# Graph convolution, then block attention on eight cores: the small graph's steps woven into the weighted products, with a new order on every queue of the tail

## The diff under test

The edit reorders every queue of the tail and touches one instruction form:

- the small tiles' four natural items are loaded and reduced first, the large tiles' two last, with indices to match;
- POOL does all four `keys_low` in one block, begun when the last `own` item has been converted, and `power` for the small tiles only behind that block; ACT's `rows_hi` copies stand ahead of the exponentials for it;
- PE's last `own_second` stands ahead of the last scores; the small graph's steps stand behind rounds 1, 2, 3, 5 and 6 of the weighted products, where they stood behind 3, 5, 6 and after them; both `keep_busy` groups go;
- ACT's outside exponentials stand behind the splits that they shared a place with;
- DVE does the small graph's degrees, residual and statistics ahead of the first `probs_lo`, and ends with the large graph where it ended with the small; `results` is cut into two functions;
- `normalise` uses a three-operand form, whose second tensor is the deviation broadcast along the row.

```diff
-    NATURAL = [(0, 1), (1, 1), (2, 0), (2, 1), (3, 0), (3, 1)]
+    NATURAL = [(2, 0), (2, 1), (3, 0), (3, 1), (0, 1), (1, 1)]
...
                 sp.wait_ge(fin_ready, QT)
+                sp.dma_start(out[QT:2 * QT].rearrange("t p f -> p t f"), fin[:, QT:2 * QT, :]).then_inc(stored, 16)
+                sp.wait_ge(fin_ready, 2 * QT)
                 sp.dma_start(out[0:QT].rearrange("t p f -> p t f"), fin[:, 0:QT, :]).then_inc(stored, 16)
...
                 mask_blocks()
-                pool.wait_ge(kT_lo_ready, KT * DG)
-                keys_low(0)
-                keys_low(1)
+                pool.wait_ge(own_ready, GROUPS)
+                for r in range(DG):
+                    keys_low(r)
                 power(xmean, rstd, DT, DT + QT, var_ready, DT + QT, rstd_ready)
-                keys_low(2)
-                keys_low(3)
+                pool.wait_ge(rstd_ready, DG + 1)
+                mask_own(QT)
                 pool.wait_ge(sn_hi_ready, 1)
...
                 own_second(DG + 2)
+                own_second(DG + 3)
                 keys_and_scores(DG - 1)
-                own_second(DG + 3)
...
                     weighted_keys(i)
                     if i + PT < 2 * DG:
                         transpose_probs(i + PT)
-                    if i == 3:
+                    if i == 1:
                         small_transposes()
-                    if i == 5:
+                    if i == 2:
                         pe.wait_ge(sT_lo_ready, 1)
                         query_products(OWN_BANK, (sT_hi, sT_lo), st_ps)
+                    if i == 3:
+                        small_scores()
+                    if i == 5:
+                        small_probs()
                     if i == 6:
-                        small_scores()
-                small_probs()
-                keep_busy(PT_BANK[2], tT_hi[:, 0, 0:P], tT_hi[:, 0, :], 8)
+                        small_weighted()
+                pe.wait_ge(su_lo_ready, 1)
+                values(OWN_BANK, (suT_hi, suT_lo), so_ps)
                 pe.wait_ge(u_lo_ready, 1)
                 values(O_BANK, (uT_hi, uT_lo), o_ps)
-                small_weighted()
-                keep_busy(PT_BANK[2], tT_hi[:, 0, 0:P], tT_hi[:, 0, :], 8)
-                pe.wait_ge(su_lo_ready, 1)
-                values(OWN_BANK, (suT_hi, suT_lo), so_ps)
...
                 keys_hi(DG - 1)
-                rows_hi(1)
+                for r in range(1, DG):
+                    rows_hi(r)
...
                     if i == 5:
+                        hi(sT_hi[:], ...)
+                        nc.scalar.copy(sn[:, :, 0:F], xk[:, DT:DT + QT, :]).then_inc(sn_hi_ready, 1)
                         exp_outside(0)
+                    if i == 6:
+                        queries_hi(OWN_BANK, stT_hi, st_ps, st_hi_ready)
+                        exp_outside(1)
                 exp_outside(2)
                 small_exps()
-                hi(uT_hi[:], ...)
                 hi(spT_hi[:], ...)
                 exp_outside(3)
-                part_weights(0, slice(0, QT))
+                act.wait_ge(out_step, 2)
+                nc.scalar.activation(zweight[:], zweight[:], ACT.Exp, scale=2 * NEG).then_inc(out_weights, 1)
+                part_weights(0, slice(QT, 2 * QT))
                 hi(suT_hi[:], ...)
+                hi(uT_hi[:], ...)
                 exp_outside(4)
                 exp_outside(5)
+                part_weights(1, slice(0, QT))
...
-                        ts(xk[:, t, :], xk[:, t, :], xmean[:, t, 0:1], rstd[:, t:t + 1], ALU.subtract, ALU.mult).then_inc(done, 1)
+                        stt(xk[:, t, :], xk[:, t, :], xmean[:, t, 0:1], rstd[:, t:t + 1].to_broadcast((P, F)),
+                            ALU.subtract, ALU.mult).then_inc(done, 1)
```

More of the change, by code:

```diff
@@ L589, in _ @@
                 pool.wait_ge(sn_lo_ready, 1)
-                mask_own(QT)
                 mask_own(QT + 1)
-                for part in range(2):
-                    power(fmean, frstd, QT * part, QT * (part + 1), fvar_ready, QT * (part + 1), frstd_ready)
+                power(fmean, frstd, QT, 2 * QT, fvar_ready, QT, frstd_ready)
+                power(fmean, frstd, 0, QT, fvar_ready, 2 * QT, frstd_ready)
             with pool.Else():
@@ L1370, in results, with statistics @@
                             ALU.mult, ALU.add).then_inc(step, 1)
-                def statistics(tiles, step):
+                def statistics(tiles, step, done):
                     for i in tiles:
@@ L1375, in statistics @@
                         nc.vector.bn_stats(fstats[:, i, :], res[:, i, :]).then_inc(fstats_ready, 1)
-                    for i in tiles:
-                        dve.wait_ge(fstats_ready, i + 1)
+                    for k, i in enumerate(tiles):
+                        dve.wait_ge(fstats_ready, done + k + 1)
                         nc.vector.bn_aggr(fmean[:, i, :], fstats[:, i, :]).then_inc(fvar_ready, 1)
@@ L1460, in _ @@
                 residuals(range(DT, DT + QT), lambda t: ps[:, OWN_BANK, (t - DT) * F:(t - DT + 1) * F])
+                probs_lo(0)
+                probs_lo(1)
+                dve.wait_ge(const_ps, 1)
+                ts(cst[:, large], consts_dense, wcols[:, 4:5], None, ALU.add).then_inc(const_ready, 1)
+                normalise(range(DT, DT + QT), DG + 1, own_normed)
                 probs_lo(2)
+                outside_natural(0)
                 probs_lo(3)
-                normalise(range(DT, DT + QT), DG + 1, own_normed)
                 probs_lo(4)
-                outside(NATURALS[0], 0, *NATURAL[0])
                 probs_lo(5)
+                lo(sT_lo[:], ps[:, OWN_BANK, :].rearrange("p (k w) -> p k w", k=KT), sT_hi[:], sT_hi_ready, 1, sT_lo_ready)
+                outside_natural(1)
                 probs_lo(6)
+                queries_lo(OWN_BANK, stT_lo, stT_hi, st_hi_ready, st_lo_ready)
+                outside_natural(2)
                 probs_lo(7)
[L1469 to L1473, removed]
                 dve.wait_ge(ss_ps, 1)
@@ L1498, in _ @@
-                dve.wait_ge(vectors_ready, 1)
-                results(range(0, QT), O_BANK, lambda i: xk[:, i, :], o_ps, res_step)
-                statistics(range(0, QT), res_step)
-                outside_small(3)
-                outside_small_weights()
-                merge_shifts(small)
-                finish(0, range(QT))
-                outside_small_sums()
-                dve.wait_ge(out_step, 5)
-                dve.wait_ge(sprobs, QT)
-                merge_sums(1, small, out_sum[:, small])
@@ L1509, in _ @@
-                results(range(QT, 2 * QT), OWN_BANK, lambda i: xk[:, DT + i - QT, :], so_ps, sres_step)
-                statistics(range(QT, 2 * QT), sres_step)
-                finish(1, range(QT, 2 * QT))
+                lo(suT_lo[:], ps[:, OWN_BANK, :].rearrange("p (k w) -> p k w", k=KT), suT_hi[:], su_hi_ready, 1, su_lo_ready)
+                outside_small_sums()
+                dve.wait_ge(sprobs, QT)
+                merge_sums(0, small, out_sum[:, small])
+                lo(uT_lo[:], ps[:, U_BANK, :].rearrange("p (k w) -> p k w", k=KT), uT_hi[:], u_hi_ready, 1, u_lo_ready)
@@ new lines, in _ @@
+                outside_natural(5)
+                outside_large()
+                merge_shifts(large)
+                dve.wait_ge(vectors_ready, 1)
+                results_bias(range(QT, 2 * QT), lambda i: xk[:, DT + i - QT, :], sres_step)
+                results(range(QT, 2 * QT), OWN_BANK, so_ps, sres_step)
+                statistics(range(QT, 2 * QT), sres_step, 0)
+                dve.wait_ge(max_step, 2)
+                dve.wait_ge(outside_done, 3 * QT)
+                merge_sums(1, large, zpart[:, 2 * QT:])
@@ L1512, in _ @@
+                results_bias(range(0, QT), lambda i: xk[:, i, :], res_step)
+                finish(0, range(QT, 2 * QT))
+                results(range(0, QT), O_BANK, o_ps, res_step)
+                statistics(range(0, QT), res_step, QT)
+                finish(1, range(0, QT))
             with dve.Else():
```

57 lines of the change are left out of this document (21 added, 36 removed).

## What the kernel has to compute

```python
def _L0_gnn_ref(input_features, adj, W, b):
    A = (adj != 0).astype(input_features.dtype)
    hidden = input_features @ W + b
    deg = jnp.sum(A, axis=0)
    return A @ hidden / deg[:, None]
def _L1_gnn_ref(x, b, edge_encoding, ptr, Wq, bq, Wk, bk, Wv, bv):
    ...
    a = jnp.where(mask, query @ key.T * scale, 0.0)
    scores = (a + b + edge_encoding) * jnp.where(mask, 1.0, -1000000.0)
    softmax = jax.nn.softmax(scores, axis=-1) * mask
    return softmax @ value
x = _layernorm(x + _L0_gnn_ref(x, adj, L0_gnn_W, L0_gnn_b), axis=-1)
x = _layernorm(x + _L1_gnn_ref(x, adj, adj, ...), axis=-1)
```

## Where the time went without the edit

| | us |
|---|---|
| median of 3 runs | 269.76 |
| their range | 269.56 to 270.39 |
| the profiled execution, own time | 271.26 |
| its span on the slowest core (core 4) | 269.5 |
| spans of the eight cores | 263.2 to 269.5 |
| DVE, last instruction begins | 265.94 |

### Its profile

How to read it: one execution, slowest core, us unless ns; L and a number is a source line. 1 busy time by engine, 2 the same in 40 slices (tenths; PEclk the granted TensorE clock), 3 DMA queues, 4 the chain that set the end, 5 groups by cost and what they waited for, 6 DMA issues and landing times.

```text
span 269.5 us, 4570 instructions; the slowest of 8 cores (263.2 to 269.5 us)
## 1 busy us (share of the span) xinstructions
PE 233.0 (86%) x1758; PEld 225.6 (84%) x1758; DVE 163.9 (61%) x296; ACT 147.2 (55%) x377; POOL 51.8 (19%) x56
## 2 busy tenths in 40 slices
PE   7899979999999999999599999979888995479600
PEld 7899979999999999999599997979787895479600
DVE  2369893456431663333478877487686887646984
ACT  2357538908793583598773493435512773532630
POOL 1049997000000000000003300030034261200011
PEclk9979999999989999999799999999999999956855
DMA  6999989999999989999999999999999980400011
GB/s 144 330 317 332 333 263 296 331 337 343 338 345 341 333 272 288 319 330 342 350 337 306 350 325 354 341 344 290 221 319 244 326 308 23 156 0 0 6 44 43
DMA packets 14343, 71.55 MB, mean 266 GB/s; under 512 B 1382, under 2 KB 4714, under 8 KB 7274
## 3 DMA queue, kind: packets, MB, share of 16 engines
q1 hardware_dynamic: 14314, 71.18, 81.0%
HBM read 70.65 MB, written 0.52 MB: 264 GB/s over the span
## 4 chain that ended last, share of the span: by engine, by line
PE 42%; DVE 22%; DMA 16%; ACT 13%; issue 4%; POOL 2%; SPq 0%; DVEq 0%; ACTq 0%; POOLq 0%
PE ps L680 26%; DMA raw<-in_adj_t 14%; PE ps L610 10%; ACT counted_edges L1006 6%; DVE least L1245 4%; PE ps L696 3%; DVE xk L1282 2%; ACT sc L1043 2%; DMA xk<-in_x_t 2%; DVE xk L1262 2%; DVE xT_lo L1171 2%; DVE xstats L1265 1%; ACT raw L1038 1%; DVE at L1179 1%; ACT xT_hi L962 1%
## 5 line engine op out<-in xcount | busy, mean ns | idle before, releaser
L680 PE MATMUL ps<-hid,at 128*128 128x256 f32 x1024 | 126.1, 285 | 6.2 <-DVE at L1179 6.2
L680 PEld LDWEIGHTS ps<-hid,at 128*128 128x128 f32 x1024 | 124.8, 193 | 7.2 <-DVE at L1179 3.9
L1179 DVE TENSOR_SCALAR at<-raw 128x2048 fp32r<-128x2048 f32 x32 | 41.8, 1307 | 45.9 <-DMA raw<-in_adj_t 24.2
L1006 ACT ACTIVATE counted_edges<-at 128x512 uint8<-128x512 f32 x72 | 44.6, 622 | 20.7 <-DVE at L1179 19.7
L1006 ACT ACTIVATE counted_edges<-raw 128x512 uint8<-128x512 f32 x66 | 40.8, 619 | 21.4 <-DVE raw L1233 20.8
L538 POOL TENSOR_TENSOR rstd<-xmean,consts 128x4 f32<-128x4 f32 (+1 forms) x5 | 3.7, 734 | 152.0 <-DVE xmean L1268 152.0
L501 POOL TENSOR_TENSOR hid<-hsum,hid 128x512 fp32r<-128x512 f32 x16 | 28.2, 1797 | 15.7 <-ACT hid L974 15.7
L1233 DVE TENSOR_SCALAR raw<-raw 128x2048 f32<-128x2048 f32 (+1 forms) x17 | 20.3, 1193 | 9.2 <-DMA raw<-in_adj_t 9.0
L1038 ACT ACTIVATE raw<-raw,ebias 128x2048 f32<-128x2048 f32 x6 | 12.0, 2004 | 19.6 <-DVE ebias L1247 19.6
L696 PE MATMUL ps<-hid,own_at 128*128 128x256 f32 x128 | 17.9, 301 | 0.4 <-DVE own_at L1228 0.4
L696 PEld LDWEIGHTS ps<-hid,own_at 128*128 128x128 f32 x128 | 17.3, 208 | 0.7 <-DVE own_at L1228 0.6
(11 more groups left out here) (192 smaller groups left out, 303.6 us busy)
## 6 DMA issues: line engine op xcount, KB each, us to landing
raw<-in_adj_t SPq DMA_DIRECT2D x49, 1024.0 KB, 13.0
raw<-in_adj_own SPq DMA_DIRECT2D x6, 1024.0 KB, 12.6
raw<-in_adj_t SPq DMA_DIRECT2D x6, 512.0 KB, 12.5
xk<-in_x_t SPq DMA_DIRECT2D x4, 512.0 KB, 6.3
xk<-in_x SPq DMA_DIRECT2D x4, 512.0 KB, 7.2
sc<-in_adj_own SPq DMA_DIRECT2D x4, 512.0 KB, 10.3
xt_spare<-in_x_t SPq DMA_DIRECT2D x3, 512.0 KB, 13.3
xt_last<-in_x_t SPq DMA_DIRECT2D x1, 512.0 KB, 17.4
```

Of the source, the lines that this page charges most:

```text
L680: last = nc.tensor.matmul(ps[:, bank + t // 2, (t % 2) * F:(t % 2 + 1) * F], at[:, k % AT, q, t * P:(t + 1) * P], hid[:, GT * g + q, half ...
L1006: last = nc.scalar.activation(counted_edges[:, q, :], edges[:, q, :], ACT.Copy, accum_out=degp[:, GT * g + q, r:r + 1])
L1179: ts(at[:, k % AT], raw[:, n % RAW], 0.0, None, ALU.not_equal).then_inc(at_ready, 1)
```

## Measured

Faster: a run takes 4.2% less time than it did.

The changed kernel takes 0.9575 of the time before, with a 95% interval of 0.9534 to 0.9616: 258.2 and 258.7 us against 269.6 to 270.4. Run again in two later sets the changed kernel gave 258.9 us (0.9566, 0.9520 to 0.9613) and 258.3 us (0.9570, 0.9534 to 0.9607). So the gain is about 11.5 us, where I forecast 14.1: faster and inside the stated range, but 2.6 us short.

What follows compares the result with a forecast made beforehand. It took a latency chain hopping between engines as the bound and summed along VectorE's queue: 13.9 + 3.1 - 1.1 - 1.2 - 0.56 = 14.1 us saved, from 269.76 to 255.7 us, range 253.0 to 260.5.

Steps and rivals of the forecast that it cites:

- Idle time of VectorE: VectorE's queue from 205 us on: six waits, 13.9 us in all, go; the final deviation's 1.1 us stays.
- The stall of the normalisation: Two small-tile normalisations beside GpSimd's key subtractions: queued ahead of the deviation, these no longer stall them; gain 3.1 us.
- The bias behind GpSimd: VectorE's bias ahead of the exponentials: falls into GpSimd's third subtraction, passes at 211.45; cost 1.2 us, bounds 0 and 3.6.
- the third rival: Bias on VectorE sits out GpSimd's whole block, to 213.9: 2.4 us more, 258.1 us; chance 0.06.
- The clock: PE's weighted rounds: full clock holds through two pauses, about 2.3 and 1.4 us, ahead of the first round.
- a sign of being wrong: PE's weighted rounds: a low granted clock there was listed among the observations that would show the forecast wrong.
- the row that I leaned on: Profile row of the kernel before: granted clock stayed at 1.00 after PE idled for most of 228 to 231 us.
- The second rival: PE's clock falls in the pauses before the rounds and comes back within them: 3.7 us, so 259.4 us; chance 0.12.
- The form in the stream, 0.56 us: Three-operand normalisation in the stream costs 0.28 us per group; two groups counted, 0.56 us, between 0 and 0.84.
- Slower: Fifth rival: PE's low clock lasts from the first round to the last, 270.6 us; chance 0.03.
- waits that come back elsewhere: Fourth rival: PE's order exposes two minima and an ACT exponential on the chain, 6.7 us lost, 262.4 us; chance 0.05.
- The margins under 0.5 us: VectorE's new queue: three inputs ready less than 0.5 us before VectorE wants them; 1.8 us if each becomes a wait.

Runs made afterwards that it cites:

- e5: Changed kernel with the small graph's steps put back on TensorE behind rounds 3, 5, 6 and after them, without filler products: 263.1 us, 0.9726.
- e6: Changed kernel with three of ScalarE's outside exponentials put ahead of the splits that they now follow: 264.0 us, 0.9759.
- e3: Kernel before, with the three-operand normalisation alone: 271.1 us, 1.0024.
- e4: Changed kernel with the old normalisation form (one tensor, two scalars per partition), GpSimd's new order kept: 257.6 us, 0.9495.
- e1: Changed kernel with the bias of the large graph's exponentials computed on ScalarE instead of VectorE: 256.9 us, 0.9497.
- e9: Changed kernel with the bias on ScalarE, the old normalisation form and 10 filler products ahead of the probabilities' transpositions: 256.1 us, 0.9504.

## Looking back

### Why the prediction was right in kind and 2.6 us short

- *Idle time of VectorE.* Right in mechanism, shown by e5 and e6. All but 1.2 us of the forecast's removals came true on the slowest core, and all of them on the three cores (1, 3, 4) whose clock was back by round 1 and did not fall again around 230 us. The size was taken from core 4, where six waits made 13.9 us; the eight cores before had 12.4 to 14.0, with a mean of 13.1 us. That is 0.8 us of the miss.
- *The stall of the normalisation.* Right, 3.0 us for 3.1 forecast, and for the reason given: the order of GpSimd's queue. e3 and e4 show that the form plays no part.
- *The bias behind GpSimd.* This is the step that failed in size: "Cost 1.2 us", from a bias that falls into the third subtraction. It fell into the fourth on most cores. The reason is that I began GpSimd's block at core 4's late `own_at`; where the last two came together, as on core 5, PE had both `own_second` ahead of the scores, so that the scores began 3.5 us after GpSimd's block (206.39 and 202.91), and not 2.1 as in my working (206.3 and 204.2). T1 grew by 2.1 us, 0.9 more than forecast. e1 shows that the wait stood on the path. The margin was thin: on five cores the bias was issued 0.2 us after the third subtraction had ended. It then waited to the end of the block, as in the third rival, but not for that rival's reason, as it was let through between two subtractions on cores 0 and 2.
- *The clock.* "By the rows the clock holds" failed; I had named a low clock during the rounds as a sign of being wrong. Every core's clock fell to 1.2 GHz in or before the transpositions. The pause was 3.4 us on most cores where I had 2.3, but it fell on core 0 too, behind 1.7 us, and e1 shows that 1.5 is enough here. So the row that I leaned on, the thin stretch of 228 to 231 us, was no guide to this pause. Core 4 alone was no safe ground either: on core 6 of the kernel before, the clock fell at the same place (0.50 from 209.5 to 212.8 us), behind a pause of only 0.2 us. The second rival came true in kind. The Trainium skill (TensorE: Matmul & The Clock Gate, Part 1) has the throttled clock as the default that activity lifts; the trace agrees, with 0.50 behind the pause. It cost less than the rival's 3.7 us: VectorE waited 0.8 to 1.0 us on three cores, and on four (0, 5, 6, 7) the clock fell again around 230 us, which neither the forecast nor a rival had. T2's mean lies 0.8 us over its least for both together.
- *The form in the stream, 0.56 us.* T1 begins 0.7 us later on the mean of cores, and 1.7 and 0.2 us later in the second and third set; e4's whole time points the same way, but no run separates it from how transfers fall. The term is not shown.
- *Sum.* Less 0.8 for the idle time, 0.9 for the bias, 0.8 for the clock and 0.1 for the normalisation, 14.1 - 2.6 = 11.5 us, as measured. That it comes out to a tenth is in part luck: each term is read from one execution, and the start of T1 differs by up to 1.5 us between the three of the changed kernel. On core 4 itself the tail went from 72.0 to 57.0 us, 15.0 for the 14.7 that I counted without the stream. That is luck too: there as well the bias sat out the fourth subtraction (2.10 us) and the clock fell, but VectorE no longer waited for the transfer that had cost it 1.56 us, so that T1 grew by only 1.1 us.
- *Slower, or waits that come back elsewhere:* neither happened. The margins under 0.5 us cost 0.2 us in two places on core 5, inside the second low stretch, and nothing on cores 1, 3 and 4.

### What to carry to other kernels

When a chain hops between engines, lay the busiest queue end to end, and price a reordering as the idle time that leaves that queue; then take each term from all cores, not from the slowest one of one execution. Before a block of work is moved earlier on an engine, list the small instructions of other engines that now stand beside it: two values per partition waited 2.1 us here, and moving them to a third engine gave 2.0 us. Where dense products follow a pause, read the granted clock behind it on every core; ten filler products held it here, for no more time than the pause had.

### What the runs showed of the hardware that I had not expected

A three-operand VectorE instruction whose second tensor is only one broadcast column per partition still waited for GpSimd (4.17 us for two, against 0.87). GpSimd's subtractions took longer too, 4.94 us for two beside 4.78.

The clock fell behind a pause of only 1.5 us (e1), in front of which PE had run the twelve two-column products of the query constants; ten filler products of 256 columns, 1.4 us in that place, held it on all eight cores (e9). And it fell a second time with hardly a pause: on core 5 of the changed kernel it is 0.61 from 232 to 236 us with PE busy throughout, behind the small scores, whose last twelve products are two columns wide; PE's only idle time since 228 us is 0.25. Round 4 ran slow there (0.63 us for two products, against 0.40). It fell so on four of the eight cores (0, 5, 6, 7), and in e9, with the same products, on none. What decides between the two was not tried.
